# FFN weights looked up by one-hot matrices on TensorE instead of compare-and-add on VectorE and GpSimd

**Profile.** One profiled execution on the slowest core, in us unless ns is written; L12 is line 12 of the kernel. 1 busy time (PEld: TensorE's weight loads), 2 busy tenths in 40 slices (PEclk: granted clock), 3 DMA queues, 4 the chain that ended last, 5 costly groups with the idle time before them and its releaser, 6 DMA issues. The chain is left out here.

```text
span 2905.9 us, 39863 instructions
## 1 busy us (share of the span) xinstructions
PE 2479.3 (85%) x12312; PEld 1818.2 (63%) x12312; DVE 2395.7 (82%) x3613; ACT 1091.3 (38%) x1963; POOL 1694.8 (58%) x1049
## 2 busy tenths in 40 slices
PE   4788888888887888888788887999993999999997
PEld 2455555545555554555455556887783899999997
DVE  4399999999999999999999994457656788888885
ACT  2423223222332232333233233333330566666664
POOL 0176666667666566766666673444341577777774
PEclk7999989999999999999999998999996999999999
DMA  8400010010011001001000104010011899999996
GB/s 262 163 22 26 25 36 11 25 36 15 21 36 36 11 25 36 14 23 36 26 21 25 36 1 161 1 44 15 29 44 70 270 271 266 269 265 268 269 265 130
DMA packets 100835, 262.00 MB, mean 90 GB/s; under 512 B 11104, under 2 KB 19680, under 8 KB 100320
## 3 DMA queue, kind: packets, MB, share of 16 engines
q1 hardware_dynamic: 61024, 173.31, 17.8%
q0 software_dynamic: 28672, 67.13, 10.7%
q10 hardware_dynamic: 11008, 20.19, 2.0%
HBM read 193.21 MB, written 67.37 MB: 90 GB/s over the span
## 5 line engine op out<-in xcount | busy, mean ns | idle before, releaser
L478 POOL TENSOR_TENSOR wsum<-wsum,pick 128x1056 f32<-128x1056 f32 x240 | 638.4, 2660 | 68.3 <-DVE pick L808 51.5
L808 DVE TENSOR_SCALAR pick<-idx,g_lut 128x1056 f32<-128x1056 int32 x256 | 449.0, 1754 | 0.0
L536 ACT ACTIVATE attn<-ps_s,nmax 128x512 f32<-128x512 f32 x256 | 174.8, 685 | 715.0 <-DVE nmax L758 715.0
L462 POOL TENSOR_TENSOR qrot<-prod 128x512 f32<-128x512 f32 x128 | 162.4, 1291 | 330.5 <-DVE prod L742 330.5
L115 PE MATMUL ps_s<-kvT,qp 128*128 128x512 f32 x256 | 123.7, 483 | 245.8 <-ACT attn L536 206.8
L1478 POOL DMA_INDIRECT out<-y_e,rows x128 | 223.9, 1749 | 98.3 <-DMA out<-y_e,rows 44.4
L115 PEld LDWEIGHTS ps_s<-kvT,qp 128*128 128x128 f32 x256 | 51.7, 202 | 351.3 <-ACT attn L536 257.5
L612 PE MATMUL ps_q<-xT,wq 128*128 128x512 f32 x512 | 232.1, 596 | 8.8 <-DMA wq<-in_wq 8.8
L674 PE MATMUL ps_t<-attnT,kv 128*128 128x512 f32 x512 | 230.3, 593 | 0.8 <-ACT attnT L545 0.8
L788 DVE MAX8 top<-left 128x8 f32<-128x512 f32 x304 | 209.1, 688 | 14.8
L790 DVE MATCH_REPLACE8 left<-top,left 128x512 f32<-128x512 f32 x288 | 194.0, 674 | 0.0
(11 more groups left out here) (224 smaller groups left out, 7184.6 us busy)
## 6 DMA issues: line engine op xcount, KB each, us to landing
raw_g<-in_w_gate SPq DMA_DIRECT2D x64, 512.0 KB, 6.2
raw_u<-in_w_up SPq DMA_DIRECT2D x64, 512.0 KB, 8.5
raw_d<-in_w_down SPq DMA_DIRECT2D x64, 512.0 KB, 5.8
idx<-in_idx SPq DMA_DIRECT2D x16, 528.0 KB, 3.6
via_lutw<-wsum ACTq DMA_DIRECT2D x16, 528.0 KB, 2.8
lw<-via_lutw SPq DMA_DIRECT2D x11, 768.0 KB, 12.2
fold<-in_woT ACTq DMA_DIRECT2D x4, 1024.0 KB, 21.3
x_sb<-in_x SPq DMA_DIRECT2D x4, 1024.0 KB, 18.4
```

Source lines behind the costliest of these rows:

```text
L478: pool.tensor_tensor(wsum[:, :], wsum[:, :], pick[:, k % PICKS, :], ALU.add)\
L536: act.activation(attn[:, b % 2, j, :], ps_s[j % 2][:, :], ACT.Exp, bias=nmax[:, b % 2, j:j + 1], accum_out=esum[:, b % 2, j:j + 1]).then_i ...
L808: dve.tensor_scalar(pick[:, k % PICKS, :], idx[:, :], float(k), g["lut"][:, k:k + 1], ALU.is_equal, ALU.mult).then_inc(s["picked"], 1)
```

**Old kernel.**

| What | Before |
|---|---|
| time, median of 3 runs | 2920.97 us (2919.85 to 2934.31) |
| the profiled execution's own time, and its span | 2907.7 us, 2905.9 us |
| PE (TensorE matmul) busy | 2479.3 us, 85% |
| DVE (VectorE) busy | 2395.7 us, 82% |
| POOL (GpSimd) busy | 1694.8 us, 58% |
| ACT (ScalarE) busy | 1091.3 us, 38% |
| granted TensorE clock, mean | 0.94 |

**Reference program.**

```python
def _ghost_linear(x, idx, lut):
    w = lut[idx]                      # idx: (1376, 512) twice, (512, 1376) once; lut: 16 values
    return jnp.einsum('bsh,oh->bso', x, w)
gate = _ghost_linear(x, gate_idx, lut)
up = _ghost_linear(x, up_idx, lut)
h = jax.nn.silu(gate) * up
return _ghost_linear(h, down_idx, lut)
...
x = x + jnp.tanh(g_xattn[0]) * _L0_xattn_ref(...)   # attention, 16 heads
x = x + jnp.tanh(g_ffn[0]) * _L0_ffn_ref(...)       # the FFN with the looked-up weights
x = x + jnp.tanh(g_xattn[1]) * _L1_xattn_ref(...)   # top-k mixing
x = x + jnp.tanh(g_ffn[1]) * _L1_ffn_ref(...)       # mixture of experts
```

**Patch.** The indices are ordered otherwise by the host and held as bf16 in memory. For each unit eight DMAs bring eight rows of 4224 indices to SBUF, each row copied to 16 partitions. VectorE compares all of it with the partition's own number (0 to 15) in one instruction, which gives a one-hot matrix of 128 x 4224 bf16. TensorE multiplies it in 33 blocks of 128x128, as the stationary operand, with a 128x24 matrix that holds the table cut into three bf16 parts for each of the eight rows. ScalarE copies the products from the two PSUM banks of the rotary step to SBUF as bf16, and GpSimd adds the three parts. GpSimd also casts the next head's indices to bf16, once a head, and ScalarE stores them. The FFN's weights come out in two arrays, and the FFN loads each of its tile groups by three DMAs in place of one a tile. Some semaphores are merged, wc and w2 share a landing buffer, and three small tables are made in the first phase.

```diff
-            def pick_add(h, k):
-                pool.wait_ge(s["picked"], h * LUT + k + 1)
...
-                    pool.tensor_tensor(wsum[:, :], wsum[:, :], pick[:, k % PICKS, :], ALU.add)\
-                        .then_inc(s["pick_added"], 1)
...
-            def pick_entry(h, k):
...
-                dve.tensor_scalar(pick[:, k % PICKS, :], idx[:, :], float(k), g["lut"][:, k:k + 1], ALU.is_equal,
-                                  ALU.mult).then_inc(s["picked"], 1)
...
+            def replicate(h, b):
+                u = h * 4 + b
+                need(sp, s["onehot_made"], u)
...
+                for r in range(SAME):
+                    row = a["idxh"][bass.ds(h, 1), b * SAME + r, :]
+                    sp.dma_start(idxr[r * LUT:(r + 1) * LUT, :], row.broadcast_to([LUT, BLOCKS * P]))\
+                        .then_inc(s["idx_rep"], 16)
...
+            def spread(h, b):
+                u = h * 4 + b
+                dve.wait_ge(s["idx_rep"], (u + 1) * 16 * SAME)
+                need(dve, s["lut_full"], u)
+                dve.tensor_scalar(onehot[:, :], idxr[:, :], g["which"][:, 0:1], None, ALU.is_equal)\
+                    .then_inc(s["onehot_made"], 1)
...
+            def look_up(h, b):
+                u = h * 4 + b
+                pe.wait_ge(s["onehot_made"], u + 1)
+                pe.wait_ge(s["cc_mul"], u + 1)
+                for j in range(BLOCKS):
+                    r, n = divmod(j, HALF_BLOCKS)
+                    mm = pe.matmul(ps_r[r][:, n * LPARTS * SAME:(n + 1) * LPARTS * SAME], onehot[:, j * P:(j + 1) * P],
+                                   g["lutm"][:, :, :].rearrange("p c r -> p (c r)"), start=True, stop=True)
+                mm.then_inc(s["lut_full"], 1)
...
+            def evac_lut(u):
+                act.wait_ge(s["lut_full"], u + 1)
+                need(act, s["lut_added"], u * 2)
...
+                    ins = act.activation(lparts[:, blocks, :, :].rearrange("p j c r -> p (j c r)"),
+                                         ps_r[r][:, 0:n * LPARTS * SAME], ACT.Copy)
+                ins.then_inc(s["lut_evac"], 1)
...
+            def lut_add(h, b):
...
+                pool.tensor_tensor(lsum[:, :, :], lparts[:, :, 2, :], lparts[:, :, 1, :], ALU.add)\
+                    .then_inc(s["lut_added"], 1)
...
+                pool.tensor_tensor(w_gu[:, b, :].rearrange("p (g r) -> p g r", r=SAME), lsum[:, 0:GROUPS, :],
+                                   lparts[:, 0:GROUPS, 0, :], ALU.add)
+                pool.tensor_tensor(w_dn[:, :, b * SAME:(b + 1) * SAME], lsum[:, GROUPS:, :],
+                                   lparts[:, GROUPS:, 0, :], ALU.add).then_inc(s["lut_added"], 1)
...
@@ TensorE, latent: the rotary banks are free again
-                    need(pe, s["cc_mul"], u)
+                    need(pe, s["lut_evac"], u)
...
@@ TensorE, one unit
                     scores(u, b, 0)
                     scores(u, b, 1)
+                    look_up(h, b)
                     if not last:
                         q_heads(u + 1, nb, nh)
...
@@ ScalarE, one unit
                     exps(u, b, (0, 1))
+                    evac_lut(u)
                     if not last:
                         evac_q(u + 1)
...
@@ VectorE, one unit
+                    spread(h, b)
                     background(h, SHARES[b][0])
                     low_part(qp, ps_q, "qp", u)
...
@@ FFN, SyncE
-                for f in tiles:
-                    sp.dma_start(lw[:, f, :], a["lutw"][:, f * F_W:(f + 1) * F_W]).then_inc(s_w[i], 16)
+                cols = slice(tiles.start * P, tiles.stop * P)
+                for m in range(2):
+                    sp.dma_start(lw[:, :, m, cols], a["lutgu"][:, :, m * FT * P + cols.start:m * FT * P + cols.stop])\
+                        .then_inc(s_w[i], 16)
+                sp.dma_start(ld[:, tiles.start:tiles.stop, :], a["lutd"][:, tiles.start:tiles.stop, :])\
+                    .then_inc(s_w[i], 16)
```

More of the change, by code:

```diff
@@ L43 @@
 LUT = 16
-PICKS = 4
 GU_W = 2 * KT * P
-F_W = GU_W + DIM
-LUT_W = FT * F_W
+LUT_W = FT * (GU_W + DIM)
 LUT_CHUNK = LUT_W // HEADS
+SAME = P // LUT
+GU_COLS, D_COLS = 2 * FT * P // HEADS, DIM // HEADS
+GROUPS = GU_COLS // SAME
+BLOCKS = GROUPS + FT
+LPARTS = 3
+HALF_BLOCKS = (BLOCKS + 1) // 2
 TOP = int(SEQ * 0.3)
@@ L59 @@
 LOWEST = -3.0e38
-assert LUT_CHUNK * HEADS == LUT_W and 8 * ROUNDS < TOP <= 8 * ROUNDS + 8
+assert LUT_CHUNK * HEADS == LUT_W and BLOCKS * P * P == LUT_CHUNK * P * LUT // BATCH and 8 * ROUNDS < TOP <= 8 * ROUNDS + 8
 def need(eng, sem, n):
@@ L119, in split_product, with flat_indices @@
     return pe.matmul(out, a_hi, b_lo, start=False, stop=stop)
+def flat_indices(chunk):
+    return chunk.rearrange("q (a n) -> (q a) n", n=LUT_CHUNK)
 def norm_stats(dve, ch, tiles, stats, mv, ve):
@@ L158, in phase_prepare @@
         xn = sb("xn1", [P, 4, DIM])
+        own = sb("own", [P, SAME])
+        entry = sb("entry", [P, 1])
+        entry_hi = sb("entry_hi", [P, 1], BF16)
+        idx0 = sb("idx0", [P, LUT_CHUNK], I32)
+        idx0h = sb("idx0h", [P, LUT_CHUNK], BF16)
         ps = banks("prep", 8)
@@ L195, in phase_prepare @@
         s_out = sem("s_out")
+        s_lut = sem("s_lut")
+        s_idx0h = sem("s_idx0h")
         block = stack.enter_context(nc.Block())
@@ L210, in _ @@
                 sp.dma_start(dst, src.partition_broadcast(P)).then_inc(s_gate, 16)
-            sp.dma_start(g["lut"][:, :], a["lut"].partition_broadcast(P)).then_inc(s_gate, 16)
+            for dst, src in ((entry[:, :], a["lut"]), (own[:, :], a["own"]), (g["which"][:, :], a["which"])):
+                sp.dma_start(dst, src).then_inc(s_lut, 16)
+            sp.dma_start(idx0[:, :], a["idx"][0]).then_inc(s_lut, 16)
             for b in range(BATCH):
@@ L224, in _ @@
                 sp.dma_start(a["w2"][heads].rearrange("h p n -> p h n"), w2[:, heads, :]).then_inc(s_fout, 16)
+            sp.wait_ge(s_idx0h, 1)
+            sp.dma_start(flat_indices(a["idxh"][0]), idx0h[:, :]).then_inc(s_fout, 16)
             for j in range(2):
                 sp.wait_ge(s_affo[j], 16 * TILES // 2)
-            sp.wait_ge(s_fout, 32 * BATCH)
+            sp.wait_ge(s_fout, 32 * BATCH + 16)
         @block.gpsimd
@@ L237, in _ @@
                     .then_inc(s_rstd, 1)
+            pool.wait_ge(s_lut, 64)
+            pool.tensor_copy(idx0h[:, :], idx0[:, :]).then_inc(s_idx0h, 1)
         @block.tensor
@@ L357, in _ @@
             ch.add(dve.tensor_scalar(g["mix"][:, 1:2], g["tmp"][:, 2:3], 0.25, None, ALU.mult))
+            dve.wait_ge(s_lut, 64)
+            for c in range(LPARTS):
+                ch.link(dve.tensor_scalar(g["lutm"][:, c, :], own[:, :], entry[:, 0:1], None, ALU.mult))
+                if c < LPARTS - 1:
+                    ch.link(dve.tensor_copy(entry_hi[:, :], entry[:, :]))
+                    ch.link(dve.tensor_tensor(entry[:, :], entry[:, :], entry_hi[:, :], ALU.subtract))
 def phase_attention(nc, a, x_sb, xT, kvT, kv, ident, g):
@@ L387, in phase_attention @@
         idx = sb("idx", [P, LUT_CHUNK], I32)
-        pick = sb("pick", [P, PICKS, LUT_CHUNK])
-        wsum = sb("wsum", [P, LUT_CHUNK])
+        idxh = sb("idxh", [P, LUT_CHUNK], BF16)
+        idxr = sb("idxr", [P, BLOCKS * P], BF16)
+        onehot = sb("onehot", [P, BLOCKS * P], BF16)
+        lparts = sb("lparts", [P, BLOCKS, LPARTS, SAME], BF16)
+        lsum = sb("lsum", [P, BLOCKS, SAME])
+        w_gu = sb("w_gu", [P, KT, GU_COLS])
+        w_dn = sb("w_dn", [P, FT, D_COLS])
         ps_q, = banks("ps_q", 1)
@@ L400, in phase_attention @@
             q_evac qp_evac exp_done t_evac ctx_evac tanh_done
-            max_done a_mul b_mul cc_mul c_add o_add recip topk kept_made picked
-            ab_add pick_added aff_out w_out
-            wc_hi wc_lo w2_hi w2_lo q_lo qp_lo ctx_lo ctx_copied""".split()
+            idx_rep lut_full lut_evac onehot_made idx_cast idx_out lut_added
+            max_done a_mul b_mul cc_mul c_add o_add recip topk kept_made
+            ab_add aff_out w_out
+            wc_hi wc_lo w2_hi w2_lo q_lo qp_lo ctx_lo""".split()
         s = {n: sem("a_" + n) for n in names}
@@ L406, in phase_attention @@
         TOPK_OPS = 2 * ROUNDS + 2
[L409 to L412, removed]
+        SHARES = ((0, 6), (6, 10), (10, 11)), ((11, 15), (15, 19), (19, 21)), \
+                 ((21, 25), (25, 29), (29, 31)), ((31, 35), (35, 39), (39, 2 * ROUNDS + 3))
         def loop(eng, body):
@@ L427, in _ @@
             wq_f = wq[:, :, :].rearrange("p k n -> p (k n)")
+            def replicate(h, b):
+                u = h * 4 + b
+                need(sp, s["onehot_made"], u)
+                stand(sp)
+                if b == 0:
+                    need(sp, s["idx_out"], h * 16)
+                stand(sp)
+                for r in range(SAME):
+                    row = a["idxh"][bass.ds(h, 1), b * SAME + r, :]
+                    sp.dma_start(idxr[r * LUT:(r + 1) * LUT, :], row.broadcast_to([LUT, BLOCKS * P]))\
+                        .then_inc(s["idx_rep"], 16)
```

(127 more changed lines are left out.)

71 lines of the change are left out of this document (30 added, 41 removed).

**Forecast.** VectorE bound attention before, TensorE after: 21.2 + 2.3 - 0.8 + 0.7 = 23.4 us a unit against 25.4; 64 units save 128 us, about 4 us given back: 2921 - 124 = 2797 us, range 2740 to 2875 us.

**Outcome.** Change in run time: -7.3%.

| | Before | After |
|---|---|---|
| time, median of 4 runs | 2926.89 us (2919.85 to 2934.31) | 2713.09 us (2711.74 to 2714.79) |
| ratio, 95% interval | | 0.927 (0.9239 to 0.930) |
| span of the profiled execution | 2905.9 us | 2708.4 us |
| PE busy | 2479.3 us, 85% | 2464.6 us, 91% |
| DVE busy | 2395.7 us, 82% | 2023.0 us, 75% |

The two traces differ by 197.5 us. The other 16 us come from setting medians against profiled executions: the profiled execution of before took 2907.7 us, 19 us less than its median, that of after 1.4 us less.

The account below looks back on a forecast made before the run.

Parts of the forecast that it names:

- Much of a pick's time is GpSimd's company: Attention, VectorE's picks: the same pick takes 0.75 us once and 2.32 us elsewhere; the slowdown from GpSimd's work also goes.
- One comparison of 4224 bf16 elements takes 2 us: Attention, VectorE: the added comparison takes 3.0 us at the undisturbed rate, 2 us assumed; VectorE falls to about 19 us.
- TensorE's largest wait, for ScalarE's exponentials: Attention: 103.6 us or 3.3 us a unit, as VectorE works through picks and top-k before the exponentials can come.
- TensorE becomes the bound: Attention: with VectorE down to about 19 us a unit, TensorE sets the pace at 23.4 us.
- The look-up costs TensorE 2.3 us a unit: Attention: 33 added products, each with a new weight load at half of the f32 load's 141 ns, cost 2.3 us.
- The clock gives back 0.8 us: Attention, TensorE: about 0.8 us a unit less, as the granted clock of 0.94 should rise when long waits go.
- Some 0.7 us of waits stay: Attention, TensorE: some 0.7 us of waits remain in each unit and are added to its time.
- The index load and the finer FFN loads give back 4 us: Outside the units: the extra index load and finer loads of the first FFN tile lose about 4 us of the saving.
- The strongest way to a slower end: Attention: look-up at 141 ns a product (4.7 us), copies and replication 1 us: 26.2 us a unit, about 2970 us; slower 0.10.

**Why the forecast was wrong in size.**

The forecast was a gain of 124 us, the measured gain is 213.8 us. The kernel became faster, as forecast, and for the reason given: VectorE set the pace in attention's 64 units. Before, it was busy 94.7% of a stretch in the middle of attention, 24 us of a 25.4 us unit, 7.0 us of that on four picks. Three kernels show this. With GpSimd's additions left out and VectorE's time filled up by repeated picks the kernel took 2915.1 us, within half a per cent of before. With the additions kept and the picks left out it took 2539.6 us, so the additions by themselves do not hold it up. With the picks kept and the additions left out it took 2647.1 us. The main cause of the gain is the time taken off VectorE: 24.1 us a unit before and 18.3 us after (1520.8 and 1150.6 us in 63 units). It was paid out only down to what TensorE needs, so a unit fell by 3.14 us, from 25.53 to 22.39, and not by 5.9. Of the 90 us between the two gains about 70 lie in the units (the forecast had 2.0 us a unit), 4 at the ends, and 16 between the medians and the profiled executions.

- "Much of a pick's time is GpSimd's company" (a pick takes longer while GpSimd works beside it) held. Without the additions a pick fell from 1.757 to 1.064 us, and 0.75 us is its shortest. After the change the company runs the other way too: GpSimd's rotary sum, 1.27 us alone, took 2.27 us when it started 0.16 us behind the 1.31 us comparison. The Trainium skill, "SBUF — State Buffer", section "SBUF: two separate sides", states that a VectorE instruction in a two-port mode, or one with two SBUF inputs against a GpSimd instruction that reads SBUF, and a GpSimd instruction share a port pair as an exclusive lock, which the one that starts first keeps for its whole instruction. The trace agrees: the sum ended 1.12 us after the comparison, close to its own 1.27 us.
- "One comparison of 4224 bf16 elements takes 2 us" was too high. It takes 1.41 us on average. As VectorE is no longer the bound, this moved the time little.
- That TensorE's largest wait, for ScalarE's exponentials, comes from VectorE's work ahead of them held: over 63 units it fell from 206.8 to 0.3 us.
- "TensorE becomes the bound" held. With each look-up product done twice the kernel took 50 us more, all of it in TensorE's busy time.
- "The look-up costs TensorE 2.3 us a unit" is the step that failed. It was taken as half of 141 ns, the recorded length of an f32 weight load, for each of 33 products. The 33 products take 0.83 us in the trace, 25 ns from start to start, and 33 more added 0.78 us. The term was 1.47 us a unit too large, 94 us in 64 units. The recorded lengths (98 ns a load, 175 ns a product) overlap and are no price. The Trainium skill, "TensorE: Matmul & The Clock Gate", section "Back-to-back issue gap", puts an isolated product of 1 to 64 moving columns at about 60 cycles, a floor of about 25 ns, and says that in a stream of weight loads and products both set the spacing. The trace agrees with the 25 ns at 24 columns, but here with a new weight load before each product, so the loads added nothing that shows.
- "The clock gives back 0.8 us" was near. TensorE's busy time without the look-up fell from 1334.1 to about 1322.9 - 63 x 0.83 = 1270.6 us, 1.0 us a unit, while the granted clock went from 0.94 to 0.98.
- "Some 0.7 us of waits stay" was too low, and hid about half of the error in the look-up. 87.6 us stay, 1.39 us a unit. 41.9 us of it are new: VectorE's comparison stands at the head of a unit, beside GpSimd's last rotary sum, and TensorE waits for that sum. With the comparison moved behind the low part of the queries that wait was gone and the kernel took 2665.2 us. Another 43.7 us are for that low part, which VectorE makes, at the first unit of a head; they fell only to 38.6 us then. In the trace six top-k steps on VectorE stand ahead of it there; no run moved them.
- "The index load and the finer FFN loads give back 4 us" came out as nothing: 7.7 us were lost ahead of attention's first context product and 7.5 us won behind its last.

With the measured terms the sum is 21.18 us of TensorE before, less 1.0 us, plus 0.83 us, plus 1.39 us: 22.4 us, the unit that the trace shows. The forecast had 23.4 us. The strongest way to a slower end, a look-up at the full 141 ns a product and copies in its way, did not happen. Its 26.2 us a unit and 2970 us do not follow from its own terms either: 23.4 us, 2.4 us more for the look-up and 1 us for the copies are 26.8 us, about 3015 us. ScalarE's copies of about 0.5 us each, of the look-up's two banks, ended no wait of TensorE in the list.

**What to carry to other kernels.**

Price an added stream of small products by start-to-start distance, read from a run of products on the same engine in the timeline; single records overlap, and a sum of their lengths can be several times too high (33 loads of 98 ns are 3.2 us, where the whole row took 0.83 us). When the busiest engine is relieved, take the next engine's need at the clock it would have without waits, since its busy time before contains slow products: 21.2 us a unit at a clock of 0.94 here, 19.7 us at 1.00. When VectorE and GpSimd both work between SBUF and SBUF, look at the shortest and the mean record of the same instruction: here the gap (0.75 and 1.757 us) was company, and a new wide VectorE instruction belongs where no GpSimd result is being waited for.

**What the runs showed of the hardware that had not been expected.**

At a granted clock of 1.00 a product with a new 128x128 bf16 weight load and 24 moving columns takes TensorE 25 ns in a row of 33, against about 0.12 us for each of the 16 f32 transposes that hold it for about 1.9 us. A VectorE comparison of 128x4224 bf16 takes 1.31 us by itself, 0.31 ns an element and partition, where the pick (a comparison and a multiplication, int32 to f32) took 0.75 us for 1056, 0.71 ns. TensorE's attention work, which had filled 21.2 us of each unit at a granted clock of 0.94, took 19.7 us at 1.00 with the picks left out, when it waited only 3.8 us in 63 units.
